# A hybrid attention kernel: input layout, normalisation split, order of turns, gathers and idle products in the first stage

## The diff under test

x and the rotary table lie in memory as one block for each chunk, where before a chunk was a stretch of columns of one array. GpSimd and ScalarE each normalise two of a chunk's four tiles, where before GpSimd did so for chunk 0 alone and took chunks 1 to 3 whole. Two memsets of GpSimd go behind the normalisation. VectorE computes the scales of chunk 0 ahead of the statistics of chunk 1. TensorE turns a chunk ahead of the key products of the chunk before it. Two of the four steps of the last key chunk's split go from VectorE to ScalarE. Head 0's two halves are gathered first, then head 1's; the gathers and value products stand at other places among the maxima. Four idle products ahead of the first gather go, and 12 come in ahead of the products of maxima 5 to 11.

```diff
@@ -42,7 +42,9 @@
 PE_STACKED = 2
 LANES = 2
 
-WARM_UP, WARM_COPY_X, WARM_SPLIT = 17, 2, 4
+WARM_UP, WARM_COPY_X = 17, 2
+
+WARM_MAX = {5: 1, 6: 1, 7: 2, 8: 2, 9: 2, 10: 2, 11: 2}
 WARM = (5, (6, 3), (0, 4), 3, (6, 3))
 WARM_COPY = 2
 HALO = 2
@@ -87,7 +89,7 @@
 S_K, S_Q = 0, PE_STACKED * 3 * SPAN
 N_SEL = S_Q + PE_STACKED * 3 * P
 
-STACK_JOBS = ((0, 0), (1, 0), (0, 1), (1, 1))
+STACK_JOBS = ((0, 0), (0, 1), (1, 0), (1, 1))
 STACK_BANKS = (0, 1, 0, 1)
 V_BANKS = (6, 2, 3, 2)
 V_HALF = TILES // 2
@@ -376,11 +378,10 @@
         @block.sync
         def _(sp):
             def load_x(c):
-                cs = slice(c * CHUNK, (c + 1) * CHUNK)
-                sp.dma_start(x[:, c * TPC:(c + 1) * TPC, :].rearrange("p n d -> p (n d)"), x_in[:, cs]).then_inc(x_loaded[c], 16)
+                sp.dma_start(x[:, c * TPC:(c + 1) * TPC, :].rearrange("p n d -> p (n d)"), x_in[c]).then_inc(x_loaded[c], 16)
 
             def load_trig(c):
-                sp.dma_start(trig[:, c], trig_in[:, c]).then_inc(trig_loaded[c], 16)
+                sp.dma_start(trig[:, c], trig_in[c]).then_inc(trig_loaded[c], 16)
 
             for c in range(CHUNKS):
                 load_x(c)
@@ -426,16 +427,17 @@
 
             pool.memset(v32[:, :, :, HD:VW], 1.0).then_inc(filled, 1)
             pool.memset(v32[:, 0:V_HALF, :, VW:STRIP], 0.0).then_inc(filled, 1)
-            pool.memset(nmax_p[:].rearrange("p a q m -> p (a q m)").bitcast(F32), 0.0).then_inc(filled, 1)
-            pool.memset(qst[:, PE_STACKED:, :].rearrange("p h t -> p (h t)").bitcast(F32), 0.0).then_inc(filled, 1)
 
             for c in range(CHUNKS):
                 pool.wait_ge(x_loaded[c], 16)
                 pool.wait_ge(shift_ready, c + 1)
-                for n in range(c * TPC, c * TPC + (TPC // 2 if c == 0 else TPC)):
+                for n in range(c * TPC, c * TPC + TPC // 2):
                     last = pool.tensor_scalar(xn[:, n, :], x[:, n, :], rstd[:, n:n + 1], shift[:, n:n + 1],
                                               ALU.mult, ALU.add)
                 last.then_inc(xn_ready[c], 1)
+
+            pool.memset(nmax_p[:].rearrange("p a q m -> p (a q m)").bitcast(F32), 0.0).then_inc(filled, 1)
+            pool.memset(qst[:, PE_STACKED:, :].rearrange("p h t -> p (h t)").bitcast(F32), 0.0).then_inc(filled, 1)
 
             def k_rest_part(c):
                 cs = slice(c * CHUNK, (c + 1) * CHUNK)
@@ -609,39 +611,57 @@
             act.dma_start(cols[:], cols_in).then_inc(cols_loaded, 16)
             act.wait_ge(eps_ready, 1)
             preload(0, ACT.Sqrt)
+
+            def normalise(c):
+
+                act.wait_ge(x_loaded[c], 16)
+                act.wait_ge(shift_ready, c + 1)
+                for n in range(c * TPC + TPC // 2, (c + 1) * TPC):
+                    last = act.activation(xn[:, n, :], x[:, n, :], ACT.Identity, bias=shift[:, n:n + 1],
+                                          scale=rstd[:, n:n + 1])
+                last.then_inc(xn_ready[c], 1)
+
+            def last_high_part():
+                act.wait_ge(k_roped, CHUNKS)
+                act.copy(parts_of(0, CHUNKS - 1), kf[:, (CHUNKS - 1) * CHUNK:]).then_inc(last_k_split, 1)
+
+            def last_mid_part():
+                act.wait_ge(last_k_split, 2)
+                act.copy(parts_of(1, CHUNKS - 1), work[:, 2, :]).then_inc(last_k_split, 1)
+
             deviation(0)
-
-            act.wait_ge(x_loaded[0], 16)
-            act.wait_ge(shift_ready, 1)
-            for n in range(TPC // 2, TPC):
-                last = act.activation(xn[:, n, :], x[:, n, :], ACT.Identity, bias=shift[:, n:n + 1], scale=rstd[:, n:n + 1])
-            last.then_inc(xn_ready[0], 1)
+            normalise(0)
             deviation(1)
             copy_turned(0)
+            normalise(1)
             deviation(2)
             copy_turned(1)
+            normalise(2)
             deviation(3)
-            preload(1, ACT.Exp)
             copy_turned(2)
             act.wait_ge(cols_loaded, 16)
             k_high_part(0)
+            normalise(3)
+            preload(1, ACT.Exp)
+            q_high_part()
             copy_turned(3)
-            q_high_part()
             k_mid_part(0)
+            q_mid_part()
             k_high_part(1)
-            q_mid_part()
+            copy_v(0)
+            k_mid_part(1)
+            k_high_part(2)
+            fill_q()
+            k_mid_part(2)
             act.wait_ge(qh_ready, 1)
             act.activation(qh[:, 0, :], bank(1, 0, HALO), ACT.Identity, bias=col(BQ))
             act.activation(qh[:, 1, :], bank(1, HALO, 2 * HALO), ACT.Identity, bias=col(BQ_SWAP)).then_inc(qh_step, 1)
-            copy_v(0)
-            k_mid_part(1)
-            fill_q()
-            k_high_part(2)
+            last_high_part()
             fill_k(0, 0)
-            k_mid_part(2)
-            fill_k(1, 0)
+            last_mid_part()
             copy_v(1)
             fill_k(0, 1)
+            fill_k(1, 0)
             copy_v(2)
             fill_k(1, 1)
             copy_v(3)
@@ -843,24 +863,25 @@
 
             last_cs = slice((CHUNKS - 1) * CHUNK, CHUNKS * CHUNK)
 
-            def split_last_k():
-
-                c = CHUNKS - 1
-                dve.wait_ge(k_roped, CHUNKS)
-                dve.tensor_copy(parts_of(0, c), kf[:, last_cs]).then_inc(last_k_split, 1)
+            def last_rest_part():
+
                 dve.wait_ge(q_low, 1)
                 dve.wait_ge(last_k_split, 1)
-                dve.tensor_tensor(work[:, 2, :], kf[:, last_cs], parts_of(0, c), ALU.subtract).then_inc(last_k_split, 1)
-                dve.wait_ge(last_k_split, 2)
-                dve.tensor_copy(parts_of(1, c), work[:, 2, :]).then_inc(last_k_split, 1)
+                dve.tensor_tensor(work[:, 2, :], kf[:, last_cs], parts_of(0, CHUNKS - 1), ALU.subtract).then_inc(last_k_split, 1)
+
+            def last_low_part():
                 dve.wait_ge(last_k_split, 3)
-                dve.tensor_tensor(parts_of(2, c), work[:, 2, :], parts_of(1, c), ALU.subtract).then_inc(last_k_split, 1)
+                dve.tensor_tensor(parts_of(2, CHUNKS - 1), work[:, 2, :], parts_of(1, CHUNKS - 1),
+                                  ALU.subtract).then_inc(last_k_split, 1)
 
             dve.memset(warm_rows.bitcast(F32), 0.0).then_inc(warm_ready, 1)
             dve.memset(v32[:, V_HALF:, :, VW:STRIP], 0.0).then_inc(filled, 1)
             statistics(0)
             variances(0)
-            for c in range(1, CHUNKS):
+            scales(0)
+            statistics(1)
+            variances(1)
+            for c in range(2, CHUNKS):
                 statistics(c)
                 scales(c - 1)
                 variances(c)
@@ -871,7 +892,8 @@
             rope_k(1, split_q)
             rope_k(2, split_q_low)
             rope_k(3)
-            split_last_k()
+            last_rest_part()
+            last_low_part()
 
             def halo_max():
                 dve.wait_ge(hs_ready, 1)
@@ -1128,7 +1150,7 @@
             pe.wait_ge(ident_loaded, 16)
 
             def turn_chunk(c):
-                pe.wait_ge(xn_ready[c], 2 if c == 0 else 1)
+                pe.wait_ge(xn_ready[c], 2)
                 if c >= 2:
                     pe.wait_ge(xnT_ready, c - 1)
                 for i in range(TPC):
@@ -1196,12 +1218,6 @@
                                          start=(part == 0), stop=(part == 2))
                 last.then_inc(k_gathered, 1)
 
-            for c in range(CHUNKS):
-                turn_chunk(c)
-                busy(WARM_COPY_X, bank(6))
-                keys(c)
-                if c == 0:
-                    queries()
 
             def project_qh():
 
@@ -1285,6 +1301,7 @@
                     pe.wait_ge(k_filled, 1)
                 if i >= 2:
                     pe.wait_ge(max_taken, i - 1)
+                busy(WARM_MAX.get(i, 0), max_banks(i)[:, 0:CHUNK])
                 if h < PE_STACKED and r % QT == 0:
                     pe.wait_ge(k_filled, STACK_JOBS.index((h, n)) + 1)
                 if h == PE_STACKED and r == 0:
@@ -1359,22 +1376,32 @@
                     last = pe.transpose(bank(n % SLOTS, q * P, (q + 1) * P), acc_sb[:, q * P:(q + 1) * P], ident)
                 last.then_inc(ring_ready, 1)
 
+            turn_chunk(0)
+            busy(WARM_COPY_X, bank(6))
+            keys(0)
+            turn_chunk(1)
+            queries()
+            turn_chunk(2)
+            keys(1)
+            turn_chunk(3)
+            keys(2)
+            values(0)
+            keys(3)
             project_qh()
-            values(0)
             gather_q()
-            busy(WARM_SPLIT, bank(0))
             gather_k(0, 0)
             values(1)
-            gather_k(1, 0)
 
             for o in ORDER:
                 if o[0] == "max":
                     max_scores(o[1])
                     if o[1] == 1:
                         gather_k(0, 1)
+                        gather_k(1, 0)
+                    if o[1] == 3:
                         values(2)
```

(7 more changed lines are left out.)

## The program it belongs to

```python
x = x + attn_a(_layernorm(x), Wq, bq, Wk, bk, Wv, bv, Wp, bp)   # 16 heads of 8, rotary, softmax over 2048 keys
x = x + ffn(_layernorm(x), W_r, W_k, W_v, mu_r, mu_k)           # mixes each row with the row before it
x = x + attn_b(_layernorm(x), W_qkv, b_qkv, W_out, b_out)       # softmax over the 16 heads of one row
x = x + ffn(_layernorm(x), W_r, W_k, W_v, mu_r, mu_k)
```

```python
q = _rope(to_heads(x @ Wq + bq)); k = _rope(to_heads(x @ Wk + bk)); v = to_heads(x @ Wv + bv)
scores = jnp.einsum('bhic,bhjc->bhij', q, k) / np.sqrt(HD)
out = jnp.einsum('bhij,bhjc->bhic', jax.nn.softmax(scores, axis=-1), v)
```

## The kernel as it stood

| | before |
|---|---|
| time, median of 3 runs | 188.95 us |
| the profiled execution: its time | 187.8 us |
| the profiled execution: span of the slowest core, and of all cores | 186.0 us, 182.2 to 186.0 us |
| mean granted TensorE clock by core | 0.915 to 0.944 |
| busy share of the span | PE 87%, DVE 71%, ACT 61%, PEld 40%, POOL 32% |
| chain that ended last, by engine | PE 59%, DVE 18%, ACT 11%, DMA 5%, issue 4% |
| granted clock, stretches 35 to 40, 40 to 45, 45 to 50 us | 0.61, 0.50, 0.84 |
| granted clock, stretches 50 to 55, 55 to 60, 60 to 65, 65 to 70 us | 0.50, 0.50, 0.65, 1.00 |

### Its profile

How to read it: one execution, slowest core, us unless ns; L and a number is a source line. 1 busy time by engine, 2 the same in 40 slices (tenths; PEclk the granted TensorE clock), 3 DMA queues, 4 the chain that set the end, 5 groups by cost and what they waited for, 6 DMA issues and landing times.

```text
span 186.0 us, 3624 instructions; the slowest of 8 cores (182.2 to 186.0 us)
## 1 busy us (share of the span) xinstructions
PE 162.5 (87%) x1333; PEld 73.7 (40%) x1333; DVE 131.4 (71%) x233; ACT 113.9 (61%) x240; POOL 60.2 (32%) x137
## 2 busy tenths in 40 slices
PE   7549988799689999999999999999887898987883
PEld 2124444353222333343433333333333473576542
DVE  5271979965985497979798997997401456999642
ACT  3031556522785698989889898998974844314151
POOL 8244555484224044532656444220110002110000
PEclk9988999855855699999999999999999999999999
DMA  5897001555344347102221012000000000000000
GB/s 97 125 345 241 13 2 46 131 83 54 51 70 71 47 68 214 16 10 21 25 21 18 10 18 25 2 4 2 0 4 0 0 4 0 0 0 0 4 0 28
DMA packets 5556, 8.67 MB, mean 47 GB/s; under 512 B 1966, under 2 KB 3136, under 8 KB 5536
## 3 DMA queue, kind: packets, MB, share of 16 engines
q1 hardware_dynamic: 3540, 6.87, 15.5%
q0 software_dynamic: 1568, 1.38, 7.1%
q10 hardware_dynamic: 432, 0.20, 0.5%
HBM read 5.37 MB, written 0.33 MB: 31 GB/s over the span
## 4 chain that ended last, share of the span: by engine, by line
PE 59%; DVE 18%; ACT 11%; DMA 5%; issue 4%; POOL 1%; SPq 0%; DVEq 0%; POOLq 0%
PE psum L1350 17%; PE psum L1333 10%; PE psum L1297 10%; ACT probs L682 5%; DMA x<-in_x 5%; PE psum L1145 2%; PE psum L1166 2%; PE psum L1315 2%; ACT L561 2%; PE psum L1359 2%; PE psum L1148 1%; DVE mpart L908 1%; DVE probs L1030 1%; DVE probs L1046 1%; PE psum L1194 1%
## 5 line engine op out<-in xcount | busy, mean ns | idle before, releaser
L908 DVE TENSOR_REDUCE mpart<-psum 128x1 f32<-128x1024 f32 x64 | 75.9, 1218 | 13.3 <-PE psum L1297 13.0
L682 ACT ACTIVATE probs<-psum 128x512 f32<-128x512 f32 x128 | 69.6, 596 | 12.1 <-PE psum L1333 9.8
L1350 PE MATMUL psum<-probs,v 128*32 128x256 f32 x512 | 41.7, 404 | 0.0
L1333 PE MATMUL psum<-qmx,kst 50*128 50x256 bf16 x256 | 26.4, 284 | 2.3 <-ACT probs L682 1.1
L1297 PE MATMUL psum<-kst,qst 50*128 50x512 bf16 x128 | 26.5, 421 | 0.2 <-DVE mpart L908 0.2
L369 POOL DMA_DIRECT2D kst<-k_parts x42 | 24.4, 590 | 1.9 <-DVE k_parts L857 1.8
L483 POOL CAST nmax_p<-nmax 128x4 bf16<-128x4 f32 x16 | 3.2, 201 | 53.8 <-DVE nmax L915 53.8
L1350 PEld LDWEIGHTS psum<-probs,v 128*32 128x32 f32 x512 | 10.9, 110 | 13.1 <-issue 11.1
L1333 PEld LDWEIGHTS psum<-qmx,kst 50*128 50x128 bf16 x256 | 9.9, 96 | 15.1 <-ACT probs L682 7.1
L1297 PEld LDWEIGHTS psum<-kst,qst 50*128 50x128 bf16 x128 | 6.1, 95 | 24.5 <-issue 20.3
L561 ACT ACT_TABLE_LOAD x8 | 10.3, 1283 | 2.2 <-issue 2.1
(11 more groups left out here) (206 smaller groups left out, 218.6 us busy)
## 6 DMA issues: line engine op xcount, KB each, us to landing
probs<-in_trig SPq DMA_DIRECT2D x4, 512.0 KB, 10.8
x<-in_x SPq DMA_DIRECT2D x4, 256.0 KB, 8.6
w_late<-in_w_late SPq DMA_DIRECT2D x1, 832.0 KB, 4.6
kst<-k_parts SPq DMA_DIRECT2D x14, 48.0 KB
kst<-k_parts POOLq DMA_DIRECT2D x14, 48.0 KB, 2.7
kst<-k_parts SPq DMA_DIRECT2D x14, 32.0 KB
kst<-k_parts POOLq DMA_DIRECT2D x14, 32.0 KB, 2.8
qst<-q_scratch SPq DMA_DIRECT2D x2, 168.0 KB
```

The source lines that it names most:

```text
L682: act.activation(probs[:, (h // 2) % 2, h % 2, KT_ITEM * g:KT_ITEM * (g + 1), :].rearrange("p t n -> p (t n)"), bank(n % SLOTS), ACT.Exp, ...
L908: dve.tensor_reduce(mpart[:, h % 2, r % QT, r // QT:r // QT + 1], max_banks(i), AX_X, ALU.max).then_inc(max_taken, 1)
L1333: last = pe.matmul(bank((first + half) % SLOTS)[:, k * OWN:(k + 1) * OWN], kst[a:b, h, t * P:(t + 1) * P], qmx[a:b, h % 2, :], start=True, ...
L1350: last = pe.matmul(acc_strips(pair)[STRIP * s:STRIP * (s + 1), :], v32[:, t, 2 * pair + e, :], probs[:, pair % 2, e, t, :], start=(it == 0 ...
```

## Forecast, written ahead of the run

A serial chain over all five engines was taken to bound the first third. Start about 3 us, casts 1.4 and gathers 1.5 made 6 us; with 1.5 us for the clock, 7.5 us in all: 181.5 us, range 176.5 to 186 us.

## On the chip

New time over old: 0.961, so faster.

The changed kernel takes 181.25 us (median of 4 runs, 181.16 to 181.42) against 188.9 us: a ratio of 0.961, 95% interval 0.958 to 0.964, so 7.7 us less.

The account below looks back on a forecast made before the run.

Parts of the forecast that it names:

- The start, "about 3 us earlier" through order: First third: scales first, shared normalisation and earlier turns start the rotation near 16 us; last rotation about 3 us earlier.
- The two casts of the last key split moved to ScalarE, 1.4 us: Last key split: casts take 0.61 us on ScalarE against 1.43 us on VectorE; two save 1.6 us, 1.4 us after hand-over.
- Head 0's keys gathered whole before head 1's, 1.5 us gained: Gathers: taking values off the way to maxima 2 and 3, which started at 38.41 us, gains about 1.5 us.
- Nothing later gives it back: After the start: the 6 us sum so far is kept, because the loop behind it only shifts left.
- The clock, 3.6 us counted as 1.5 us: TensorE, 50 to 62 us: idle products holding full clock over 12 us give 3.6 us; 1.5 us counted.
- The way to the other side, 190 us: Maxima: clock stays 0.5, idle products cost double, ScalarE becomes the wait; gain lost, 190 us; slower given 0.04.

## Afterwards

### Why the prediction was right, and where its steps were not

The time was forecast at 181.5 us and came out at 181.25 us, but by other terms than the sum had, and the agreement to 0.3 us is luck. The main cause of the 7.7 us is the pair of changes that have nothing to do with the order of work. With the block layout of x and the rotary table and the 12 idle products ahead of maxima 5 to 11, and all else as before, the kernel took 182.99 us against 188.21 us: 5.2 us. The idle products alone gave 1.7 us (186.98 against 188.7 us). The whole new order of the start brings the median core nothing measurable on top of the pair (178.3 against 178.6 us, on two chips); it draws the cores together (slowest core span 179.6 in place of 181.9 us over all runs), which is worth the last 1.7 us where no core is held at a granted clock of 0.81.

- **The start, "about 3 us earlier" through order.** The last rotation ended 4.9 us earlier on the slowest cores (26.08 against 30.96 us). The step that was missing is the landing: the forecast had no term for the layout. With the changed kernel put back to the old layout alone, the second chunk of x was ready 1.9 us later and the first rotation began 2.7 us later; in another profile with that same start of the program the two were 1.1 and 1.4 us. Between 3 and 7 us the DMA engines of the median core moved 128 GB/s with the old layout and 229 GB/s with the new; on one core it was 104 to 116 in place of 259 to 273 GB/s. The order is good for 2 to 3.2 us at the first rotation by itself (16.48 or 15.21 us against 18.45 us), but only for 1.5 us with the new layout under it (13.79 against 15.33 us). A likely reason, which no run isolates, is that both shorten the same wait of VectorE for chunk 1. The Trainium skill, page "DMA: Bandwidth & Descriptors", section "Latency and other measured facts", has tiles copied between HBM tensors whose row pitch is a large power of two at 103 to 207 GB/s and advises to lay tiles out contiguously. The pitches it lists are 512 KiB to 8 MiB, and no run here shows those; x had a pitch of 8 KB, and by the rates above the traces agree with the advice.
- **The two casts of the last key split moved to ScalarE, 1.4 us.** They gave 0.6 us: from the end of the last rotation to the end of the split took 4.43 us before and 3.86 us after. The casts did fall from 1.43 to 0.61 us. But ScalarE could start the first only at 27.00 us, 0.9 us after its input was there at 26.08 us, since it still had a cast of another chunk and two small activations ahead of it in its order.
- **Head 0's keys gathered whole before head 1's, 1.5 us gained.** The wrong sign. The join of head 0's maxima (VectorE's last step for them) did come 0.8 us earlier by it, but with the old order of gathers and value products in the changed kernel the median core was 1.4 us faster (177.55 against 178.95 us on one chip). The new order takes a gather out of the time in which TensorE waits for the last key split, where its 0.83 us cost nothing, and puts it on the path at half clock (two gathers, 2.77 us, ahead of maxima 2 and 3).
- **"Nothing later gives it back."** About 2 us were given back between the joins of heads 0 and 1 (10.3 us in place of 8.4 us). The gathers account for it: with their old order the stretch took 8.6 us in place of 11.1 us on one chip. The idle products ahead of head 1 (0.43 us for one in the chain) and a clock that fell to 0.5 near 27 us and not near 36 us stand there too, but their shares were not separated.
- **The clock, 3.6 us counted as 1.5 us.** The ratio of products, 37 to 53 in 5 us, sized it well: the stretch from the join of head 1's maxima to that of head 3's went from 14.93 to 11.68 us, 3.25 us, and without the idle products it took 3.8 us more again. Part of that fit is chance: the forecast had TensorE busy throughout from 50 to 62 us, but from 50 to 55 us it was busy for 3.93 us of 5. Alone, the idle products were worth 1.7 us of the time, so the 1.5 us that were counted come near to what they bring without the rest.
- **The way to the other side, 190 us.** The clock did not stay at 0.5 in the maxima of heads 2 and 3, and ScalarE did not become the wait. Still the changed kernel took 193.19 us on another chip, against 188.02 us of the kernel before, by a mechanism that the forecast had not named: cores that leave full clock for 0.81 at 22 to 24 us, and come back to 0.81 and not to 1.00 after the stretch at 0.50.

So the sum was right because an unseen term, the layout, stood in for what casts and gathers did not bring. By the median core it is worth 3.45 us where it is added to the idle products in the old order (182.05 to 178.6 us), 2.5 us where it is undone in the changed kernel (180.8 against 178.3 us), and 1.25 us in the new order without idle products (183.1 against 181.85 us); these pairs were timed on different chips.

### What to carry to other kernels

Price the loads of a serial start by what the DMA engines move while they are busy, over all cores: a share of 0.9 at 110 GB/s is a reason to try another layout before any order is changed. Put idle products where TensorE idles ahead of a stretch at half clock, look whether the clock then holds, and count what they cost in the chain; and before work is moved out of an engine's wait, ask what it cost there, since a gather in a wait was free and the same gather ahead of a maximum cost 1.4 us. Time a change on more than one chip: the same kernel gave a ratio of 0.961 on one and 1.024 on another. Of the kernels here, layout and idle products in the old order are the safer choice: 182.99 us against 188.21 us, and no core at 0.81 in 4 runs.

### What the runs showed of the hardware

**A third level of the clock.** Beside 1.0 (2.4 GHz) and 0.5 (1.2 GHz), cores in pairs (0 and 1, 2 and 3, and so on) ran at a granted clock of 0.81, and ended 10 to 13 us after the other cores of the same run. In all six profiles that have such cores, 22 cores in all, they leave 1.00 between 22 and 26 us, go through their stretches at 0.50 like the others, and return to 0.81 to the end. The pair changes from run to run. On the three chips of the experiments it came in 28 of 30 runs of kernels with the new order of the start, also with the order alone (4 of 6), and in none of 21 runs of the kernel before nor of 8 runs of the two variants with the old order; on the chip of the first measurement it came in none of 4. One of the 4 runs of the kernel before on that first chip took 196.25 us; its cores are not on record, so the kernel before is not shown to be free of the level everywhere. That the level goes with the new order on the three chips is shown; what in the order brings it about was not isolated, and stays open. Its onset says where to look: ahead of the first gather of keys, in the turns and projections of the last chunks, and not in the loop over heads. Four parts are not needed for it: layout, idle products ahead of the maxima, the absence of those ahead of the first gather, and the order of gathers; it came with each of them undone.

The Trainium skill, page "TensorE: Matmul & The Clock Gate", section "Seeing it yourself", tells of a peak-current limiter that holds a die at 13/16 of 2.4 GHz once three of its cores run dense matmuls. The level agrees, 13/16 being 0.8125. The extent does not: here cores 0 and 1 were at 0.81 while cores 2 and 3 of the same die were at 1.00 from 50 to 140 us, and the measurement decides.

**A core that never loses its clock.** With layout and idle products in the old order, two of eight cores kept 1.00 from 10 to 170 us and ended at 174.8 and 175.1 us, 3.2 to 3.5 us ahead of the changed kernel's median core. The other six fell to 0.50 between 30 and 37 us. An earlier start is not what saved the two: their rotations began at 14.64 and 15.01 us, and a core that began at 13.98 us fell all the same. As an estimate from these spans, what is left in the start is worth 3 us or more.
